# Second attention of a two-layer decoder: turned weights, entries' work and a unit's norming change their places in the engines' order

### What is the reference?

```python
q = rope(rmsnorm(x @ Wq + bq))                       # 16 heads of 128
w_cmp = softmax((x @ Wcmp + bcmp).reshape(B, C, 4))  # C = 64
entries = einsum('bcr,bcrh->bch', w_cmp, x.reshape(B, C, 4, 256))
ck = rope(rmsnorm(entries @ Wk + bk)); cv = entries @ Wv + bv
sc = where(causal, q @ ck.T * scale, NEG)
tv, ti = top_k(sc, 8)
ctx_sparse = softmax(tv) @ cv[ti]
lk = rope(rmsnorm(x @ Wlk + blk)); lv = x @ Wlv + blv
ctx_local = softmax(where(band, q @ lk.T * scale, NEG)) @ lv
out = (ctx_sparse + ctx_local) * 0.5 @ Wo + bo
```

### Which lines change?

In slots whose number leaves 1 when divided by 3, the unit is normed ahead of the maxima (there, those of a pair's second head); elsewhere the order stays. In the ring, the transposes of a head's weights come first in a slot instead of behind the unit's, but in slots that leave 2. Of the entries' work, the subtraction of the maximum goes in front of the bias of its slot, the exponential and the shares come one slot earlier, and the two weighted sums are taken in slots 12 and 14 of a batch instead of 14 and 15.

```diff
--- before.py
+++ after.py
@@ -1775,7 +1775,8 @@
             out.append((b + 1, "c", 0))
         bh, h = at_slot(slot, 1)
         if bh is not None and head_of(h) is not None:
-            out.append((bh, "l", head_of(h)))
+
+            out.insert(len(out) if slot % 3 == 2 else 0, (bh, "l", head_of(h)))
         bm, m = pair_behind(slot, 4)
         if bm is not None:
             out.append((bm, "x", m))
@@ -2079,8 +2080,6 @@
                 nc.scalar.activation(sp2[:, m % 2], sp2[:, m % 2], ACT.Exp).then_inc(xe_ready, 1)
             if b is not None and head_of(n) is not None:
                 heads(b, head_of(n))
-            if b is not None and b + 1 < B and n == W_SLOT + 2:
-                entry_exps(b + 1)
             bu, u = unit_behind(slot, 0)
             first = [e for e in ring(slot) if slot % 3 == 2 and e[1] in "tuc"]
             for e in first:
@@ -2090,6 +2089,8 @@
             for e in ring(slot):
                 if e not in first:
                     turned(e)
+            if b is not None and b + 1 < B and n == W_SLOT + 1:
+                entry_exps(b + 1)
             if b is not None and n == 1:
                 entries_again(b)
             if b is not None and b + 1 < B and n == E_SLOT + 1:
@@ -2279,11 +2280,17 @@
             bh, h = at_slot(slot, 1)
             if bh is not None and head_of(h) is not None:
                 normalise(bh, head_of(h))
+            bu, u = unit_behind(slot, 1)
+            normed = bu is not None and unit_of(u)[0] != "v"
+            ahead_of = slot % 3 == 1
+            if normed and ahead_of:
+                unit_normed(bu, u)
             if b is not None and head_of(n) is not None:
                 maxima(b, head_of(n))
-            bu, u = unit_behind(slot, 1)
-            if bu is not None and unit_of(u)[0] != "v":
+            if normed and not ahead_of:
                 unit_normed(bu, u)
+            if coming and n == W_SLOT + 1:
+                entry_less_max()
             bu, u = unit_behind(slot, 0)
             if bu is not None:
                 bias_in(bu, u)
@@ -2297,11 +2304,9 @@
             if coming and n == W_SLOT:
                 entry_logits(b + 1)
             if coming and n == W_SLOT + 1:
-                entry_less_max()
-            if coming and n == W_SLOT + 2:
                 entry_shares(b + 1)
-            if coming and W_SLOT + 4 <= n < W_SLOT + 4 + HC:
-                entry_sums(b + 1, n - W_SLOT - 4)
+            if coming and n in (W_SLOT + 2, W_SLOT + 4):
+                entry_sums(b + 1, (n - W_SLOT) // 2 - 1)
             if coming and n == E_SLOT + 1:
                 entries_meansq(b + 1)
             if coming and n == E_SLOT + 2:
```

### Where does the old version spend its time?

The page is one execution under the profiler, slowest core; times in us unless marked ns, Lnnn a source line. Parts: engine busy times, 40 slices in busy tenths (PEclk is TensorE's granted clock), DMA queues, the critical chain, the costliest instruction groups (busy, mean ns, idle before and its releaser), DMA issues. The chain is left out here.

```text
span 1677.0 us, 23645 instructions
## 1 busy us (share of the span) xinstructions
PE 1532.6 (91%) x7335; PEld 1115.7 (67%) x7370; DVE 1060.4 (63%) x2782; ACT 772.4 (46%) x1900; POOL 781.4 (47%) x903
## 2 busy tenths in 40 slices
PE   7899769999999999999997889989989998999998
PEld 6889547877787787647465556656656667855646
DVE  4798447777777776633344767767767775743331
ACT  3566357877777777411111434434444444421010
POOL 4997145656656565400014656756756752210101
PEclk9999879999999999999999999999999999999999
DMA  8444393322322330530022000000000015000000
GB/s 307 158 179 177 121 379 126 126 101 101 126 86 92 126 128 24 184 145 1 0 90 63 1 1 1 1 1 1 1 1 1 1 60 194 1 1 1 13 1 13
DMA packets 38204, 131.35 MB, mean 78 GB/s; under 512 B 6240, under 2 KB 22880, under 8 KB 25664
## 3 DMA queue, kind: packets, MB, share of 16 engines
q1 hardware_dynamic: 38080, 129.85, 20.8%
HBM read 107.81 MB, written 22.02 MB: 77 GB/s over the span
## 5 line engine op out<-in xcount | busy, mean ns | idle before, releaser
L1821 PE MATMUL ps<-big,x_and_work 128*128 128x512 f32 x384 | 187.1, 610 | 0.0
L126 POOL TENSOR_TENSOR x_and_work<-x_and_work 128x512 f32<-128x512 f32 (+1 forms) x22 | 23.8, 1084 | 324.3 <-DVE x_and_work L118 323.8
L821 ACT ACTIVATE x_and_work<-ps 128x512 f32<-128x512 f32 (+1 forms) x68 | 40.6, 597 | 237.6 <-PE ps L711 237.6
L1626 POOL TENSOR_TENSOR x_and_work<-x_and_work 128x512 f32<-128x512 bf16 x64 | 74.1, 1157 | 142.9 <-DVE x_and_work L1669 142.9
L1846 PE MATMUL ps<-consts,x_and_work 128*128 128x128 f32 x528 | 86.6, 288 | 53.1 <-POOL x_and_work L1803 30.6
L2321 POOL TENSOR_TENSOR big<-big,consts 128x4 f32<-128x4 f32 x64 | 65.4, 1021 | 146.0 <-DVE big L2133 142.1
L937 DVE TENSOR_TENSOR x_and_work<-ps,x_and_work 128x512 f32<-128x512 f32 (+1 forms) x66 | 45.6, 691 | 138.5 <-PE ps L717 137.7
L711 PE MATMUL ps<-x_and_work,side 128*128 128x512 f32 (+1 forms) x272 | 130.2, 601 | 0.0
L1237 PE MATMUL ps<-ring,xq 128*128 128x512 f32 x384 | 117.2, 436 | 12.0 <-issue 6.1
L717 PE MATMUL ps<-x_and_work,side 128*128 128x512 f32 (+1 forms) x272 | 128.0, 593 | 0.0
L746 PE MATMUL ps<-big,x_and_work 128*128 128x256 f32 (+1 forms) x544 | 127.1, 387 | 0.0
(11 more groups left out here) (336 smaller groups left out, 4117.2 us busy)
## 6 DMA issues: line engine op xcount, KB each, us to landing
ring<-blocks SPq DMA_DIRECT2D x48, 1024.0 KB, 5.0
blocks<-ring SPq DMA_DIRECT2D x20, 1024.0 KB, 3.8
wproj<-blocks SPq DMA_DIRECT2D x8, 1024.0 KB, 12.6
side<-in_f_wg SPq DMA_DIRECT2D x2, 2112.0 KB, 11.5
side<-in_f_wu SPq DMA_DIRECT2D x2, 2112.0 KB, 14.8
big<-in_b_wproj SPq DMA_DIRECT2D x1, 4096.0 KB, 29.1
big<-in_f_wd SPq DMA_DIRECT2D x2, 2048.0 KB, 16.5
big<-in_b_wq SPq DMA_DIRECT2D x1, 2048.0 KB, 12.8
```

The costliest lines, as they stand in the source:

```text
L1626: nc.gpsimd.tensor_tensor(sp[:, pair % 2, :], ybf[:, pair % 2, :], mbf[:, pair % 2, :], ALU.add)
L1821: last = nc.tensor.matmul(ps[:, PJ_BANK[u % 2], :], xT[b % 2][:, c, t * P:(t + 1) * P], wt[:, c, cols], start=c == 0, stop=c == HC - 1)
```

### What were the times without the change?

| | |
|---|---|
| median of 3 runs | 1685.73 us (1682.52 to 1691.07) |
| profiled execution, its time / its span | 1679.1 us / 1677.0 us |
| TensorE matmul busy | 1532.6 us, 91% |
| VectorE busy | 1060.4 us, 63% |
| GpSimd busy | 781.4 us, 47% |
| ScalarE busy | 772.4 us, 46% |
| 1185 to 1290 us (inside the second attention) | TensorE 91.43 us, VectorE 75.80, ScalarE 46.29, GpSimd 65.49; granted clock 0.97 |

### What was predicted before the run?

The prediction took TensorE as busy most of the second attention, stalling at the ring's transposes for GpSimd's rotation and VectorE's weights. Terms 10 - 5 + 3 gave 8 us less, rounded down to 7: 1679 us, range 1664 to 1693.

### Faster or slower?

Change in run time: +0.54%.

The change makes the kernel slower: 1690.95 us (median of 13 runs, 1688.85 to 1696.93) against 1682.72 us before (13 runs beside them), a ratio of 1.0054 with a 95% interval of 1.0040 to 1.0068. The profiled execution after took 1688.85 us with a span of 1686.8 us, 9.8 us more than before, and the second attention accounts for nearly all of it: from the first maxima of its first pair to those of its last (line 2188 of the kernel after, 2187 of the kernel before) it takes 490.6 us instead of 481.1. Five of the 13 runs after took 1695.37 to 1696.93 us, at a mean granted clock of TensorE of 0.968 to 0.971; the other eight, at 0.973 to 0.977, took 1688.85 to 1691.13 us.

What follows compares the result with a forecast made beforehand.

Steps and rivals of the forecast that it cites:

- What bounds the stage: Second attention: TensorE busy mostly, stalling at the ring's transposes; rotation about 1.4 us sooner, most stall moving to the weights' transposes.
- The step that failed: Second attention, every second pair, where no second wait follows: earlier rotation gains 0.6 us, 16 times, 10 us.
- The term that was too small: Other 16 pairs: maxima later by the norming's 0.68 us, then ScalarE's exponentials and squares; 0.3 us each, 5 us back.
- The rival that was named: All 32 pairs: later maxima delay exponentials, bank release and squares by 0.5 us, rotation gains nothing; 1698 us; slower-by-over-0.5% chance 0.15.
- The weights turned in front of a unit: Ring of the second attention: changes one slot in six and nothing on the path.
- The entries, 3 us less: Subtraction of the maximum goes into an idle wait for a late projection: about 1 us in each of three batches.

### Why was the prediction wrong?

The cause of the measured outcome is the norming of a unit ahead of a pair's second maxima. With everything else of the change in place and the norming put back behind the maxima, the kernel took 1681.25 us, 0.9992 of before; the whole change took 1690.95 us, 1.0054. The harm has two forms. Of the pairs of heads, every second one (called even here) norms in a slot that projects a unit of q; there the norming makes VectorE wait and costs time at any clock: alone there, 1693.99 us, and by a fit over 134 runs 7.0 us over before at the same granted clock of TensorE. The other pairs (odd) norm in a slot that projects a unit of v; there the loss goes with the clock: alone there, 1689.06 us, none of it left at the same clock, with the mean granted clock at 0.970 instead of 0.974, and with TensorE 37.9 us at its lower level in the second attention instead of 25.1. That the lower clock comes from the shifted waits is read from the traces, where it falls at them; it was not tried by itself.

How the whole change's 8.2 us divide is not settled. The fit leaves 6.1 us (give or take 1.5) over before at the same clock; the trace of the whole change loses 9.5 us in the second attention with 10.4 us more at the lower clock, so up to 5.2 of them go with the clock. And the two forms don't add: with the norming of the even pairs alone put back, their loss was gone and the kernel still took 1695.54 us.

- **What bounds the stage.** That the stall would move from the unit's transposes to those of the weights, since VectorE has the same work ahead of them, was right. The norming came 1.2 us sooner, not 1.4, as it has to wait for GpSimd's root: with it ahead in the even pairs alone, it began 1.04 us after the start of the root instead of 2.27, in the last batch's first pair. TensorE's waits for rotation, a head's weights and ScalarE's copies were 19.2, 7.2 and 4.7 us in 350 us before and 1.5, 18.4 and 11.5 after; all its waits in front of transposes were 34.0 us before and 36.4 after.
- **The step that failed: 0.6 us gained in every second pair, 10 us.** It was to come where no second wait followed, in the odd pairs. There the earlier rotation found its bank still full: the unit's transposes then waited 1.99 us for ScalarE's copy, which follows the exponentials, which follow the delayed maxima, and the weights waited another 1.19 us; one wait of 2.96 us had become 3.18 us. The nine odd pairs free of the next batch's entries' work gained nothing, 0.56 us more in sum, and with the norming ahead in the odd pairs alone the kernel took 1689.06 us, ratio 1.0038 (1.0016 to 1.0060). The sum had counted 16 such pairs; 15 have a norming.
- **The term that was too small: 0.3 us lost in each of the other 16 pairs, 5 us.** The direction and the cause were right, later exponentials and squares. The size was 0.56 us a pair (5.07 us over the nine pairs without entries' work that have a norming). With the norming ahead in the even pairs alone, the maxima of the last batch's first pair came later not by the norming's 0.68 us but by 0.82, since VectorE now stood 0.19 us for GpSimd's root, and it stood another 0.25 us for the squares. With the norming put between two parts of the maxima, where neither wait arose, this pair's loss fell from 0.48 to 0.17 us; in the time of the whole kernel, 1692.68 us against 1693.99, that can't be told.
- **The rival that was named** had 0.5 us in all 32 pairs and the rotation gaining nothing, 1698 us. Its mechanism held in the even pairs, 0.56 us each, and the rotation gained nothing in the odd ones. Slower by over 0.5% was given a chance of 0.15, and the ratio of 1.0054 (1.0040 to 1.0068) lies at that bound.
- **The weights turned in front of a unit** were given nothing, rightly: alone they measured 0.9996 (0.9978 to 1.0014).
- **The entries, 3 us less.** With the entries' work alone moved the kernel took 1679.09 us, 0.9984 (0.9963 to 1.0006), and 2.4 us less in the trace: the size holds, but the interval includes no change.
- **Not in the sum at all: TensorE's clock.** Each 0.001 of mean granted clock goes with 1.35 us over 134 runs. With the even pairs' norming alone put back, the clock fell to 0.966 and the kernel took 1695.54 us, though the even pairs were nearly as fast as before. Why the clock holds better in the whole change (0.974) than without that part stays open; the traces show only that the slow stretches of the second attention, but for one at its start, begin at one or more waits in front of transposes.

### What carries over to other kernels?

When a wait is to be shortened, look at what the same engine waits for next, and which engine paces both: here an operand 1.2 us earlier bought nothing, because the next operand came from VectorE and the bank from ScalarE. Moving 0.68 us of work in front of an operation whose result another engine waits for delays that whole chain, and it adds waits of its own where the moved work's input is only just ready. Parts of a reordering should be timed together as well as alone, since stalls that changed place went with a lower clock of TensorE here, and the parts didn't add.

### What did the runs show of the hardware?

With the norming ahead in the odd pairs alone, TensorE's clock moved the time of an order that at equal clock costs nothing that the fit can tell. Behind waits of 2.15 and 0.99 us four projecting matmuls took 3.62 us there, behind 2.34 and 0.64 us they took 2.75 us in the kernel before, and at full clock 1.88 us; the two levels are 1.2 and 2.4 GHz. The Trainium skill ("TensorE: Matmul & The Clock Gate", Terms) puts the penalty at the throttled time times one minus the clock's share; by that, an estimate, 0.001 of mean clock is 0.002 of the span at half speed, with half of it lost, 1.7 us of 1685. The runs measured 1.35 us (1.13 to 1.57), somewhat less. That TensorE is waiting anyway in a part of the slow time would do this, and so would the rounding of each run's clock to 0.001; neither was tried.

One norming took 0.69 us in the kernel before, where it came later in the slot, and 1.53 us beside a GpSimd operation on 128x512 values with the norming ahead in the even pairs alone. It is that of slot 7 of the last batch; timeline before:

```profile
1324.76 1.04 POOL L126 TENSOR_TENSOR x_and_work<-x_and_work,big 128x512 f32<-128x512 f32 x1
...
1325.98 0.69 DVE L2140 TENSOR_TENSOR x_and_work<-x_and_work,big 128x512 f32<-128x512 f32 x1
```

and with the norming ahead:

```profile
1335.46 1.04 POOL L126 TENSOR_TENSOR x_and_work<-x_and_work,big 128x512 f32<-128x512 f32 x1
1335.53 1.53 DVE L2140 TENSOR_TENSOR x_and_work<-x_and_work,big 128x512 f32<-128x512 f32 x1 [0.19 <-POOL big L2325]
```

The operation on GpSimd started 0.07 us earlier and kept its usual 1.04 us. The Trainium skill ("SBUF — State Buffer", SBUF: two separate sides) describes the port pair of the two engines as an exclusive lock for a whole instruction, and these rows agree with it. In the same slot of the second and third batches the norming took 1.53 and 1.52 us. That this is why the pair of slots 6 to 8 lost 0.8 us in these batches, where its neighbours lost 0.5, was not tried by itself.
